# Five stores of four steps put between the last six loads in one DMA queue

## The chip, the cores and the metric

The kernel runs on the 8 NeuronCores of one Trainium2 chip, each with its own program data and no exchange between them. The metric is the device time in microseconds of the slowest core. Cores 0 to 3 are one die, 4 to 7 the other.

## The reference

For a batch of 512 and 30 fields of 128 numbers, every pair of fields (i, j) with i < j, 435 in all, has its own 128 x 128 matrix. The result of a pair is field i times its matrix, multiplied element by element with field j:

```python
pairs = np.array(list(combinations(range(F), 2)))   # F = 30
v_i = feature_emb[:, idx_i]                          # (512, 435, 128)
v_j = feature_emb[:, idx_j]
proj = jnp.einsum('bpd,ped->bpe', v_i, W)            # W: (435, 128, 128)
return proj * v_j
```

All of it is float32.

## The kernel before

The pairs are dealt over the cores so that each core needs only 14 fields (its slots 0 to 13) and computes 57 pairs, its steps 0 to 56; an eighth of one further pair, shared by all cores, comes behind the steps. Everything is held transposed: 128 partitions are the 128 numbers of a field, and the 512 columns are the batch. A core's whole input (57 matrices of 128 columns, 14 fields of 512, and the shared part) and its whole output lie in SBUF at once, in the tiles `inputs` and `results`, so no buffer is ever reused there. Only `projections`, the 8 banks of PSUM, is reused, one bank for each step in turn.

*A step.* TensorE multiplies the step's matrix with the 512 columns of field i into one bank (`pe.matmul`, line 153; the trace shows it as two weight loads and two matmul instructions, so 57 steps are 114). VectorE multiplies the bank with field j into `results` (`dve.tensor_tensor`, line 167). TensorE waits for a load once, ahead of the first step of that load (lines 149 and 150), and for VectorE to have emptied the bank of eight steps earlier (lines 151 and 152). VectorE waits for the load of field j at that field's first use (lines 164 and 165) and for the matmul. Semaphores count: `projected` the matmuls, `multiplied` the multiplies, `loaded[k]` each load by itself. Six matmuls of zeros (line 144) come ahead of step 0.

*The loads.* `LOADS` (line 54) lists 13 loads. Each brings one or two fields and the matrices of the steps that these allow; they lie side by side, so that a load is one block of columns. Loads 0 to 12 start at steps 0, 1, 3, 6, 10, 14, 19, 25, 29, 34, 39, 45 and 51. A column of 128 partitions is 512 B, which makes them 320, 640, 448, 512, 512, 576, 640, 512, 576, 576, 640, 640 and 768 KB (1 KB is 1024 B), 7360 KB in all. Loads 8 to 12 bring one field each and 5, 5, 6, 6 and 6 matrices; load 12 has the shared part too.

*The stores.* `STORES` (line 58) has 14 stores of four steps, 1024 KB each, and one of the last step and the shared part, 288 KB. Store g waits on SP until `multiplied` has reached its last step (line 135), 4, 8, 12 and so on.

*The order.* Every transfer is issued by SP, in one queue: first all 13 loads (lines 127 and 128; `load` is line 120, the DMA itself line 123), then the 15 stores in order (lines 131 to 137). At the end SP waits until all stores have landed (line 138). ACT and GpSimd issue nothing.

Of the kernel before, what the change touches and what calls it, by code (L numbers as in the profile page):

```python
# [53 lines left out]
LOADS = (  # L54
    ((0,), 1), ((1, 2), 2), ((3,), 3), ((4,), 4), ((5,), 4), ((6,), 5), ((7,), 6),
    ((8,), 4), ((9,), 5), ((10,), 5), ((11,), 6), ((12,), 6), ((13,), 6),
)
STORES = (4,) * 14 + (1,)

FIRST_MULTIPLIES = {j: t for t, (i, j) in reversed(list(enumerate(PAIRS)))}  # L60

WARM_UP = 6

# [28 lines left out]
def build(nc, in_dram, out_dram):  # L92
    with ExitStack() as ctx:  # L93
        inputs = ctx.enter_context(nc.sbuf_tensor("inputs", [DIM, INPUT_COLS], F32))
        results = ctx.enter_context(nc.sbuf_tensor("results", [DIM, RESULT_COLS], F32))
        zeros = ctx.enter_context(nc.sbuf_tensor("zeros", [DIM, DIM], F32))
        projections = ctx.enter_context(nc.psum_tensor("projections", [DIM, BANKS * BATCH], F32))
        shared_w = inputs[:, SHARED_COL:SHARED_COL + DIM]
        shared_x_i = inputs[:, SHARED_COL + DIM:SHARED_COL + DIM + SHARED_ROWS]
        shared_x_j = inputs[:, SHARED_COL + DIM + SHARED_ROWS:INPUT_COLS]  # L100
        shared_result = results[:, STEPS * BATCH:RESULT_COLS]

        loaded = [ctx.enter_context(nc.semaphore(f"loaded_{k}")) for k in range(len(LOADS))]
        warm_up_zeroed = ctx.enter_context(nc.semaphore("warm_up_zeroed"))
        projected = ctx.enter_context(nc.semaphore("projected"))
        multiplied = ctx.enter_context(nc.semaphore("multiplied"))
        stored = ctx.enter_context(nc.semaphore("stored"))

        block = ctx.enter_context(nc.Block())

        def field(s):
            return inputs[:, SLOT_COL[s]:SLOT_COL[s] + BATCH]

        def weight(t):
            return inputs[:, W_COL[t]:W_COL[t] + DIM]

        def bank(t):
            return projections[:, (t % BANKS) * BATCH:(t % BANKS + 1) * BATCH]

        def load(engine, k):  # L120
            a, b = LOAD_COL[k], LOAD_END[k]
            block_of = in_dram[DIM * a:DIM * b].rearrange("(p c) -> p c", p=DIM)
            engine.dma_start(inputs[:, a:b], block_of).then_inc(loaded[k], 16)  # L123

        @block.sync
        def _(sp):
            for k in range(len(LOADS)):
                load(sp, k)


            for g in range(len(STORES)):
                last = g == len(STORES) - 1
                a = STORE_START[g] * BATCH
                b = RESULT_COLS if last else STORE_END[g] * BATCH
                sp.wait_ge(multiplied, STEPS + 1 if last else STORE_END[g])
                block_of = out_dram[DIM * a:DIM * b].rearrange("(p c) -> p c", p=DIM)
                sp.dma_start(block_of, results[:, a:b]).then_inc(stored, 16)
            sp.wait_ge(stored, 16 * len(STORES))

        @block.tensor  # L140
        def _(pe):
            pe.wait_ge(warm_up_zeroed, 1)
            for n in range(WARM_UP):
                pe.matmul(bank(BANKS - 1)[:, 0:DIM], zeros[:, :], zeros[:, :], start=True, stop=True)  # L144

            for t, (i, j) in enumerate(PAIRS):

                assert SLOT_LOAD[i] <= W_LOAD[t]
                if t in LOAD_STEPS:
                    pe.wait_ge(loaded[W_LOAD[t]], 16)  # L150
                if t >= BANKS:
                    pe.wait_ge(multiplied, t - BANKS + 1)
                pe.matmul(bank(t), weight(t), field(i), start=True, stop=True).then_inc(projected, 1)  # L153

            pe.wait_ge(multiplied, STEPS - BANKS + 1)
            pe.matmul(bank(STEPS)[:, 0:SHARED_ROWS], shared_w, shared_x_i,  # L156
                      start=True, stop=True).then_inc(projected, 1)

        @block.vector
        def _(dve):  # L160
            dve.memset(zeros[:, :], 0.0).then_inc(warm_up_zeroed, 1)  # L161

            for t, (i, j) in enumerate(PAIRS):
                if t == FIRST_MULTIPLIES[j]:
                    dve.wait_ge(loaded[SLOT_LOAD[j]], 16)
                dve.wait_ge(projected, t + 1)
                dve.tensor_tensor(results[:, t * BATCH:(t + 1) * BATCH], bank(t), field(j),  # L167
                                  ALU.mult).then_inc(multiplied, 1)

            dve.wait_ge(projected, STEPS + 1)  # L170
            dve.tensor_tensor(shared_result, bank(STEPS)[:, 0:SHARED_ROWS], shared_x_j,  # L171
                              ALU.mult).then_inc(multiplied, 1)
# [50 lines left out]
```

## Time and profile before

| what | us |
|---|---|
| time, median of 3 runs | 73.33 (73.31 to 73.97) |
| time of the profiled execution | 73.04 |
| span of its slowest core, core 7 | 71.3 |
| spans of all cores | 69.5 to 71.3 |
| TensorE matmul busy, core 7 | 63.6 (89%) |
| TensorE weight loads busy | 28.3 (40%) |
| VectorE busy | 39.7 (56%) |
| moved by the DMA queue | 22.51 MB, 91.2% of the 16 engines' span |
| over the span | 316 GB/s (7.54 MB read, 14.97 MB written) |

The span runs from a core's first instruction to its last; the profiled execution's time has 1.7 us more around it. Busy shares are means over the whole span. An issue of a DMA on SP is shown with the time from issue to landing, that is until its semaphore had its full count; in a queue with work ahead of it that time is mostly waiting in the queue.

### The profile page before, as it was taken

The numbers are of one execution on the slowest core, as the hardware profiler recorded it, in microseconds if no ns is written. First come the engines' busy times: TensorE is split into PE (matmuls) and PEld (weight loads), VectorE is DVE, ScalarE is ACT, GpSimd is POOL, SyncE is SP. The second block draws the span as 40 slices with busy tenths as digits, with TensorE's granted clock in tenths as the row PEclk, the third lists the DMA queues.
The fourth block names the chain that finished last, engine by engine and source line by source line (L and its number), as shares of the span: only waits on it lengthen the run. The fifth ranks groups of instructions, "written<-read, shape, count | busy, mean of one in ns | idle before, by whom it ended". The sixth has DMA issues, their size and how long they took to land.

```text
span 71.3 us, 391 instructions; the slowest of 8 cores (69.5 to 71.3 us)
## 1 busy us (share of the span) xinstructions
PE 63.6 (89%) x128; PEld 28.3 (40%) x128; DVE 39.7 (56%) x59; POOL 0.2 (0%) x4
## 2 busy tenths in 40 slices
PE   4981799999999999999999999999999999999400
PEld 4930443444343443444434434344343443434100
DVE  0000345888667657656756755765765675676600
POOL 1000000000000000000000000000000000000000
PEclk9999857999888888888888888888888888888885
DMA  0998999999999999999999999999999989477394
GB/s 0 227 239 211 298 317 324 300 296 333 343 327 364 321 416 438 432 359 349 354 354 354 359 345 331 349 372 349 363 340 345 340 299 386 170 299 290 166 423 166
DMA packets 4034, 22.54 MB, mean 316 GB/s; under 512 B 448, under 2 KB 448, under 8 KB 2240
## 3 DMA queue, kind: packets, MB, share of 16 engines
q1 hardware_dynamic: 4032, 22.51, 91.2%
q14 instruction: 1, 0.01, 0.1%
q8 instruction: 1, 0.02, 0.1%
HBM read 7.54 MB, written 14.97 MB: 316 GB/s over the span
## 4 chain that ended last, share of the span: by engine, by line
PE 83%; DMA 9%; DVE 1%; SPq 1%; issue 0%; DVEq 0%
PE projections L153 83%; DMA inputs<-in_dram 9%; DVE results L167 1%; SPq L123 1%; DVEq L93 0%
## 5 line engine op out<-in xcount | busy, mean ns | idle before, releaser
L153 PE MATMUL projections<-inputs 128*128 128x512 f32 x114 | 60.5, 701 | 2.1 <-DMA inputs<-in_dram 2.1
L167 DVE TENSOR_TENSOR results<-projections,inputs 128x512 f32<-128x512 f32 x57 | 39.4, 692 | 26.8 <-PE projections L153 20.1
L153 PEld LDWEIGHTS projections<-inputs 128*128 128x128 f32 x114 | 25.3, 223 | 36.6 <-issue 32.7
L144 PE MATMUL projections<-zeros 128*128 128x128 f32 x12 | 2.9, 434 | 1.0 <-DVE zeros L161 1.0
L144 PEld LDWEIGHTS projections<-zeros 128*128 128x128 f32 x12 | 2.6, 329 | 1.0 <-DVE zeros L161 1.0
L156 PEld LDWEIGHTS projections<-inputs 128*128 128x128 f32 x2 | 0.4, 223 | 0.6 <-issue 0.6
L161 DVE MEMSET zeros<- 128x128 f32 x1 | 0.2, 165 | 0.8 <-PEq L203 0.8
L156 PE MATMUL projections<-inputs 128*128 128x64 f32 x2 | 0.4, 274 | 0.0
L171 DVE TENSOR_TENSOR results<-projections,inputs 128x64 f32<-128x64 f32 x1 | 0.2, 215 | 0.0
L203 POOL MEMSET const-bfloat16-1.0<- 128x1 bf16 x1 | 0.1, 101 | 0.0
L203 POOL MEMSET const-uint8-127<- 128x1 uint8 x1 | 0.1, 101 | 0.0
L203 POOL MEMSET const-float32-0.0<- 128x1 f32 x1 | 0.1, 98 | 0.2 <-issue 0.2
L203 POOL MEMSET const-float32-1.0<- 128x1 f32 x1 | 0.1, 98 | 0.0
## 6 DMA issues: line engine op xcount, KB each, us to landing
out_dram<-results SPq DMA_DIRECT2D x14, 1024.0 KB, 11.4
inputs<-in_dram SPq DMA_DIRECT2D x4, 640.0 KB, 15.3
inputs<-in_dram SPq DMA_DIRECT2D x3, 576.0 KB, 15.4
inputs<-in_dram SPq DMA_DIRECT2D x3, 512.0 KB, 10.1
inputs<-in_dram SPq DMA_DIRECT2D x1, 768.0 KB, 19.3
inputs<-in_dram SPq DMA_DIRECT2D x1, 448.0 KB, 7.4
inputs<-in_dram SPq DMA_DIRECT2D x1, 320.0 KB, 3.4
out_dram<-results SPq DMA_DIRECT2D x1, 288.0 KB, 3.5
```

The source lines that it names most:

```text
L123: engine.dma_start(inputs[:, a:b], block_of).then_inc(loaded[k], 16)
L144: pe.matmul(bank(BANKS - 1)[:, 0:DIM], zeros[:, :], zeros[:, :], start=True, stop=True)
L153: pe.matmul(bank(t), weight(t), field(i), start=True, stop=True).then_inc(projected, 1)
L156: pe.matmul(bank(STEPS)[:, 0:SHARED_ROWS], shared_w, shared_x_i, start=True, stop=True).then_inc(projected, 1)
L161: dve.memset(zeros[:, :], 0.0).then_inc(warm_up_zeroed, 1)
L167: dve.tensor_tensor(results[:, t * BATCH:(t + 1) * BATCH], bank(t), field(j), ALU.mult).then_inc(multiplied, 1)
L171: dve.tensor_tensor(shared_result, bank(STEPS)[:, 0:SHARED_ROWS], shared_x_j, ALU.mult).then_inc(multiplied, 1)
L203: nc = bacc.Bacc("TRN2", target_bir_lowering=False, num_devices=CORES)
```

## The change

Line 137's store becomes a function `store(g)` with the same wait and the same DMA. SP issues loads 0 to 8; behind each of the loads 8 to 12 it now issues one store, 0 to 4; then stores 5 to 14. The loads' order among themselves, the stores' order and waits, and the programs of TensorE and VectorE are as before.

```diff
--- before.py
+++ after.py
@@ -59,6 +59,9 @@
 
 FIRST_MULTIPLIES = {j: t for t, (i, j) in reversed(list(enumerate(PAIRS)))}
 
+
+FIRST_BETWEEN = 8
+
 WARM_UP = 6
 
 
@@ -124,17 +127,20 @@
 
         @block.sync
         def _(sp):
-            for k in range(len(LOADS)):
-                load(sp, k)
-
-
-            for g in range(len(STORES)):
+            def store(g):
                 last = g == len(STORES) - 1
                 a = STORE_START[g] * BATCH
                 b = RESULT_COLS if last else STORE_END[g] * BATCH
                 sp.wait_ge(multiplied, STEPS + 1 if last else STORE_END[g])
                 block_of = out_dram[DIM * a:DIM * b].rearrange("(p c) -> p c", p=DIM)
                 sp.dma_start(block_of, results[:, a:b]).then_inc(stored, 16)
+
+            for k in range(len(LOADS)):
+                load(sp, k)
+                if k >= FIRST_BETWEEN:
+                    store(k - FIRST_BETWEEN)
+            for g in range(len(LOADS) - FIRST_BETWEEN, len(STORES)):
+                store(g)
             sp.wait_ge(stored, 16 * len(STORES))
 
         @block.tensor
```

## Rows read from the trace of the kernel before

**Rows 1.** Spans of the cores: span, mean granted clock.

```profile
core 0: 70.5 us, clock 0.833
...
core 7: 71.3 us, clock 0.827
```

**Rows 2.** The chain that ended last: shares, then core 7's and core 0's long piece.

```profile
PE projections L153 83%; DMA inputs<-in_dram 9%; DVE results L167 1%; SPq L123 1%; DVEq L93 0%
...
7.53 59.01 PE projections L153 x112
...
6.94 57.42 PE projections L153 x112
```

**Rows 3.** Groups of instructions, core 7: busy, mean ns, idle before and its releaser.

```profile
L153 PE MATMUL projections<-inputs 128*128 128x512 f32 x114 | 60.5, 701 | 2.1 <-DMA inputs<-in_dram 2.1
L167 DVE TENSOR_TENSOR results<-projections,inputs 128x512 f32<-128x512 f32 x57 | 39.4, 692 | 26.8 <-PE projections L153 20.1
```

**Rows 4.** Line 123 on core 7: all 13 loads, then loads 7 and 8.

```profile
L123 SPq DMA_DIRECT2D inputs<-in_dram x13: 377/570/850, 0.7 to 8.2; - x13
...
DMA to landing us min/median/max: 3.4/13.5/19.3
...
L123 SPq DMA_DIRECT2D inputs<-in_dram x2: 661/722/782, 4.6 to 5.4; - x2
...
DMA to landing us min/median/max: 14.3/14.8/15.4
```

**Rows 5.** Line 137 on core 7: stores 0 and 1, then stores 2 and 3.

```profile
L137 SPq DMA_DIRECT2D out_dram<-results x2: 344/346/348, 12.9 to 16.3; - x2
...
DMA to landing us min/median/max: 17.2/17.2/17.2
...
L137 SPq DMA_DIRECT2D out_dram<-results x2: 332/332/332, 20.0 to 24.2; - x2
...
DMA to landing us min/median/max: 15.0/15.6/16.3
```

**Rows 6.** Line 137 on core 7: stores 11 and 12.

```profile
L137 SPq DMA_DIRECT2D out_dram<-results x2: 332/332/333, 57.8 to 62.1; - x2
...
DMA to landing us min/median/max: 3.9/4.4/5.0
```

**Rows 7.** Line 137 on core 7: stores 13 and 14, the last two.

```profile
L137 SPq DMA_DIRECT2D out_dram<-results x2: 332/332/333, 66.2 to 67.4; - x2
...
DMA to landing us min/median/max: 3.5/3.8/4.2
```

**Rows 8.** Line 137 on core 0: store 12, then stores 13 and 14.

```profile
L137 SPq DMA_DIRECT2D out_dram<-results x1: 333/333/333, 59.9 to 59.9; - x1
...
DMA to landing us min/median/max: 7.0/7.0/7.0
...
L137 SPq DMA_DIRECT2D out_dram<-results x2: 332/332/333, 64.1 to 65.2; - x2
...
DMA to landing us min/median/max: 4.5/4.7/4.8
```

**Rows 9.** Stretches of core 7: us, busy by engine, clock, DMA share, GB/s.

```profile
2.00:8.00 6.00, 3.91 (x13) 2.48 (x12) 0.49 (x1) 0.00 (x0) 1.00 0.98 246
...
8.00:16.00 8.00, 8.00 (x16) 3.42 (x15) 4.81 (x8) 0.00 (x0) 0.79 0.99 306
16.00:24.00 8.00, 8.00 (x17) 3.42 (x16) 5.57 (x9) 0.00 (x0) 0.84 1.00 338
24.00:32.00 8.00, 8.00 (x16) 3.38 (x16) 5.13 (x9) 0.00 (x0) 0.81 1.02 404
32.00:40.00 8.00, 8.00 (x16) 3.34 (x15) 5.44 (x8) 0.00 (x0) 0.81 1.01 352
```

**Rows 10.** Stretches of core 7 and of core 0: the granted clock (third from the end).

```profile
8.00:12.00 4.00, 4.00 (x7) 1.61 (x6) 1.58 (x3) 0.00 (x0) 0.57 0.99 310
...
8.00:16.00 8.00, 8.00 (x20) 3.44 (x19) 6.23 (x9) 0.00 (x0) 0.97 1.00 313
```

## The prediction

> **What bounds the kernel now.** I read the spans of the cores first: core 7 is the slowest at 71.3 us, core 0 stands at 70.5 [rows 1]. The kernel's time is that of the slowest core, so a gain on core 0 alone is worth nothing, and a loss there is free up to 0.8 us. Next the chain that ended last: TensorE holds 83% of the span, the first loads 9%, VectorE 1% [rows 2]. Piece by piece, core 7's chain is one unbroken run of 112 matmul instructions from 7.53 us, 59.01 us long [rows 2]; on core 0 the same run takes 57.42 us. TensorE itself idles 2.1 us in all, for loads, ahead of that run [rows 3]. VectorE follows: it is busy for 39.4 us and idle for 26.8, most of that waiting for TensorE [rows 3]. So from 7.5 us to the last matmul no transfer is waited for; transfers set only the first 7.5 us and what comes behind the last result.
>
> Now the queue. SP issues all 13 loads between 0.7 and 8.2 us, and the last lands 19.3 us after its issue, at 27.5 us [rows 4]. Store 0 is issued at 12.9 us and lands 17.2 us later, at 30.1 [rows 5]: it stands behind every load. Issue to landing then falls from 17.2 us (stores 0 and 1) through 15.0 (store 3) to 5.0 (store 11) and 3.9 (store 12) [rows 5, 6]. A store of 1 MB with an empty queue ahead takes 3.9 us, so core 7 has worked off its backlog by store 12. The last two stores are issued at 66.2 and 67.4 us, as their results come ready, and land after 4.2 and 3.5 us, at 70.4 and 70.9 [rows 7]. The end of core 7 is thus TensorE's end, plus VectorE, plus one store of 288 KB behind one of 1 MB. Core 0 is another case: its store 12 is issued at 59.9 us and takes 7.0 us, 3.1 more than with an empty queue, and stores 13 and 14 take 4.5 and 4.8 us [rows 8]. Core 0's tail is set partly by backlog; core 7's is not.
>
> **The change, part by part.** No instruction and no byte is added or removed. SP issues loads 0 to 8, then store 0, load 9, store 1, load 10, store 2, load 11, store 3, load 12, store 4. What changes is where five stores stand among loads 9 to 12, and that each of these loads now sits on SP behind the wait of a store for VectorE.
>
> *Issue.* Load 9 goes out when store 0 has been issued, at 12.9 + 0.35 us; load 10 behind store 1 at 16.6; load 11 behind store 2 at 20.3; load 12 behind store 3 at 24.5 [rows 5]. Before, they went out from 6.1 to 8.2 us. Behind the waiting stores nothing else stands on SP but those loads and later stores, and no other engine issues a transfer.
>
> *Landing.* One queue, worked off in order, so I count bytes. A column of 128 partitions is 512 B. Loads 0 to 8 are 4736 KB, loads 9 to 12 are 576, 640, 640 and 768 KB, a store of four steps is 1024 KB. Load 8 is issued at 5.4 us and lands 15.4 us later, at 20.8 [rows 4]. The order up to it is unchanged. Load 9 will have 6336 KB up to its end. Before, the queue stood at 4736 KB at 20.8 us and at 7360 KB at 27.5: 6336 falls at 20.8 + 6.7 x 1600/2624 = 24.9 us. Load 10 ends at 8000 KB, between 27.5 (7360) and 30.1 (8384): 29.1 us. Load 11 ends at 9664 KB, between store 1's landing (9408 KB, 16.3 + 17.2 = 33.5) and store 2's (10432 KB, 20.0 + 16.3 = 36.3): 34.2 us. Load 12 ends at 11456 KB, exactly where store 3 landed: 24.2 + 15.0 = 39.2 us [rows 5]. These loads land some 3 to 12 us later than before (load 12: 39.2 against 27.5).
>
> *When they are needed.* Load 9 is first used by step 34, load 10 by 39, load 11 by 45, load 12 by 51. Store 3 (step 15 done) is issued at 24.2 us, store 11 (step 47) at 57.8: 33.6/8 = 4.2 us for a store, 1.05 for a step [rows 5, 6]. A step's matmul starts one matmul of 1.05 and one multiply of 0.7 us ahead of its result. Step 35 is done at 24.2 + 5 x 4.2 = 45.2 us, so step 34's matmul starts at 45.2 - 1.05 - 1.75 = 42.4; step 39's at 49.4 - 1.75 = 47.7; step 45's at 57.8 - 2.1 - 1.75 = 53.9; step 51's at 62.1 - 1.75 = 60.3. Against landings at 24.9, 29.1, 34.2 and 39.2 the slack is 17.5, 18.6, 19.7 and 21.1 us. Cost 0; TensorE's own work hides it.
>
> The rows show that slack without any rule. The Trainium skill, "DMA: Bandwidth & Descriptors", section "Rules for kernel authors", says to issue a DMA early and to wait on it late; that rule speaks against holding four loads back, and by it the sum would get worse. By this trace load 12 is there 33 us before its use now and would still be 21 us before it, so it agrees with the rule only for loads without such slack.
>
> *Does the queue ever run dry?* When store 3 is issued at 24.2 us, 9664 KB have been issued, and by the count above the queue reaches that only at 34.2 us. The engines keep their backlog of 10 us, so no transfer time is lost. Cost 0.
>
> *The first microseconds.* SP no longer issues from 6.1 to 8.8 us. TensorE's long run starts at 7.53 us, when load 1 is in [rows 2], and the queue moved 246 GB/s from 2 to 8 us, while loads were being issued, against 306 from 8 to 16 [rows 9]. If the issues themselves slow the engines, 1.4 us of the wait (6.1 to 7.5) would run up to 1 - 246/306 = 20% quicker: 0.3 us. At the other end, 0; below nothing there is no reason for it. The first loads of a queue just starting are the likelier cause of the 246, so I take 0.1 us of gain.
>
> *The rate of mixed traffic.* It isn't shown directly. Loads alone ran at 306 and 338 GB/s, stores alone at 352, and 24 to 32 us, where the last loads and the first stores meet, at 404 [rows 9]. Bounds: 306 below, 404 above. The stretch from load 8's end to store 3's end was 6720 KB (6.88 MB) in 39.2 - 20.8 = 18.4 us, 374 GB/s. At 404 it would take 17.0 us, 1.4 us less; at 306, 22.5 us, 4.1 more. The nearest row is 24 to 32, so I expect the backlog to shrink by about 1 us. On core 7 that is worth nothing, as its backlog is gone before the tail: at most store 13's 4.2 - 3.9 = 0.3 us. On core 0 it can be up to 4.8 - 3.5 = 1.3 us, which does not count, as core 0 isn't the slowest.
>
> *The sum.* The profiled execution took 73.04 us with its span of 71.3, so 1.7 us lie around the span. 73.04 + 0 - 0.1 - 0 = 72.9. The median of the runs shown, 73.33, is 0.29 above that execution, so I predict 73.2 us.
>
> The Trainium skill, "HBM Reference", section "Specifications (TRN2)", gives an effective 358 GB/s per core with both cores of a pair active. The trace's 404 over 8 us is above it, so this stretch doesn't agree; were mixed traffic held to 358, the stretch would take 6.88/0.358 = 19.2 us, 0.8 us longer than now.
>
> **Rivals.**
>
> *A. Faster: an early stall goes, and with it a slow clock.* Core 7 ran from 8 to 12 us at a granted clock of 0.57 of full, that is mostly at the lower level of 1.2 GHz, after TensorE had idled 2.1 us for loads [rows 3]; core 0 had 0.97 from 8 to 16 us [rows 10], and its run is 59.01 - 57.42 = 1.6 us shorter. If quieter issue brings loads 1 and 2 in a little sooner, cores such as 7 keep their clock and end about as core 0 does. Core 0's own tail then counts, and a drained queue shortens it. The slowest core would fall from 71.3 to about 70.4, and the time to 73.33 - 0.9 = 72.4 us. For it: the 246 GB/s. Against: load 9 goes out only 1.4 us before load 1 is in, and what decides the dip looks like chance from core to core.
>
> *B. Slower: loads and stores in turn slow each other.* Then the backlog grows where they alternate, from 20.8 us on, and core 0 pays, as its backlog lasts to the end. It decides from a loss of 0.8 us on core 0, that is if the 18.4 us become over 19.2, below 358 GB/s by core 7's count. At the 338 of 16 to 24 us the stretch takes 20.4 us, 2.0 more: core 0 at 72.5, 1.2 over 71.3, and a time of 74.5 us. At 306 it is 4.1 more, core 0 at 74.6 and the time at 76.6. Against it stands the 404 where both kinds met.
>
> *C. Slower: a held-back load starves TensorE.* Each us that load 9 lands after 42.4 us is one on the chain. Even at 306 GB/s load 12 lands at 20.8 + 22.5 = 43.3 us, 17 us ahead of its need. To cost 1%, 0.7 us, load 9 would have to land 18 us later than I count; the time would be 74.0 and more.
>
> *D. Nothing moves at all,* as the queue has a backlog in any order: this ends as the forecast does, at 73.3, and only the landings tell it apart.
>
> **How the numbers follow.** Forecast, with D: 0.72. A: 0.16, B: 0.10, C: 0.02. A measurement of this kernel can tell about 1% (0.7 us) from no change. The runs of before lie from 73.04 to 73.97, so the likeliest case alone spans 72.8 to 73.9. A adds the side down to 72.3; of B, the milder half up to 74.4 is taken in, and the rest left out with C. Faster by over 1%: 0.16; within 1%: 0.72; slower: 0.12.
>
> **What would show it.** Right: load 12 lands between 36 and 40 us; TensorE waits for loads only before about 9 us, some 2 us in all; core 7's run of matmuls is again 57 to 59 us; core 0's store 12 takes clearly under 7.0 us from issue to landing; the last two stores of the slowest core land after about 4 and 3.5 us. Wrong: a wait of line 153's matmuls for inputs behind 40 us (C); under 358 GB/s from 20 to 40 us with longer landings of stores 12 to 14 (B); no core with a clock near 0.57 from 8 to 12 us and a slowest span near 70.4 (A).

## The result: slower, and the profile after

The changed kernel takes 76.01 us (4 runs, 75.33 to 76.22) against 73.65 for the kernel before (4 runs, 73.31 to 74.19): a ratio of 1.029, interval 1.024 to 1.035. The forecast was 73.2 us and no change, the range ended at 74.4. The profiled execution took 76.22 us.

The spans of the cores (span, mean granted clock), which answer to [rows 1]:

```profile
core 0: 72.9 us, clock 0.916
...
core 3: 74.4 us, clock 0.911
...
core 7: 72.3 us, clock 0.892
```

The chain that ended last and its long piece on core 3, now the slowest ([rows 2]), and the group of line 159's matmuls, line 153 before ([rows 3]):

```profile
PE projections L159 69%; DMA inputs<-in_dram 8%; DVE results L173 1%; SPq L126 1%; DVEq L96 0%
...
7.28 51.38 PE projections L159 x112
...
L159 PE MATMUL projections<-inputs 128*128 128x512 f32 x114 | 53.4, 631 | 1.3 <-DMA inputs<-in_dram 1.3
```

TensorE has one unbroken run again, and it waits only 1.3 us for loads: no held-back load starves it. But the run ends at 7.28 + 51.38 = 58.7 us, 8 us earlier than core 7's before (7.53 + 59.01 = 66.5), and the span is 3.1 us longer. The end no longer hangs on TensorE. The stretches of core 3, with columns as in [rows 9], say what it hangs on:

```profile
8.00:16.00 8.00, 8.00 (x14) 3.15 (x13) 3.62 (x6) 0.00 (x0) 1.00 1.00 314
16.00:24.00 8.00, 8.00 (x20) 3.60 (x19) 6.57 (x10) 0.00 (x0) 1.00 1.02 344
24.00:32.00 8.00, 8.00 (x20) 3.55 (x19) 6.40 (x10) 0.00 (x0) 1.00 1.03 285
32.00:40.00 8.00, 8.00 (x20) 3.48 (x19) 6.42 (x10) 0.00 (x0) 1.00 1.01 299
40.00:48.00 8.00, 8.00 (x20) 3.61 (x19) 6.50 (x10) 0.00 (x0) 1.00 1.00 385
```

Over each stretch up to 24 us the queue moves as much as before. From 24 to 40 us, where loads and stores alternate, it moves 285 and 299 GB/s against 404 and 352; within single microseconds it falls to half:

```profile
20.00:21.00 1.00, 1.00 (x4) 0.42 (x3) 0.78 (x2) 0.00 (x0) 1.00 0.92 178
25.00:26.00 1.00, 1.00 (x4) 0.52 (x3) 0.73 (x2) 0.00 (x0) 1.00 0.95 176
26.00:27.00 1.00, 1.00 (x4) 0.43 (x3) 0.70 (x2) 0.00 (x0) 1.00 0.92 208
```

The DMA share stays at 1.0: the engines are never idle, each packet takes longer. GB/s over 16 times the share is what one busy engine moves: 285/(16 x 1.03) = 17 B/ns, against 404/(16 x 1.02) = 25 before. Load 12, then stores 13 and 14, from issue to landing on core 3:

```profile
L126 SPq DMA_DIRECT2D inputs<-in_dram x1: 442/442/442, 24.6 to 24.6; - x1
...
DMA to landing us min/median/max: 20.0/20.0/20.0
...
L136 SPq DMA_DIRECT2D out_dram<-results x2: 332/332/332, 58.5 to 59.5; - x2
...
DMA to landing us min/median/max: 13.2/13.9/14.5
```

Load 12 lands at 44.6 us (39.2 was worked out), and the last two stores, issued by 59.5 us, stand in the queue for 13 to 14.5 us and land by 74.0; before they took 4.2 and 3.5 us on core 7 [rows 7].

### The profile page after: what moved, and what is told of

Its sections match the earlier page's. It is cut to its first block, busy times and chain, and to the rows that moved or that the text cites. A ratio compares the mean times of both kernels' runs of the same rounds, so it can differ in the third digit from the quotient of the medians.

```text
span 74.4 us, 391 instructions; the slowest of 8 cores (72.0 to 74.4 us)
## 1 busy us (share of the span) xinstructions
PE 56.4 (76%) x128; PEld 25.8 (35%) x128; DVE 39.7 (53%) x59; POOL 0.2 (0%) x4
## 4 chain that ended last, share of the span: by engine, by line
PE 69%; DMA 8%; DVE 1%; SPq 1%; issue 0%; DVEq 0%
PE projections L159 69%; DMA inputs<-in_dram 8%; DVE results L173 1%; SPq L126 1%; DVEq L96 0%
## 5 line engine op out<-in xcount | busy, mean ns | idle before, releaser
L159 PE MATMUL projections<-inputs 128*128 128x512 f32 x114 | 53.4, 631 | 1.3 <-DMA inputs<-in_dram 1.3
L159 PEld LDWEIGHTS projections<-inputs 128*128 128x128 f32 x114 | 22.8, 202 | 31.4 <-issue 28.3
L162 PEld LDWEIGHTS projections<-inputs 128*128 128x128 f32 x2 | 0.4, 190 | 0.5 <-issue 0.5
## 6 DMA issues: line engine op xcount, KB each, us to landing
out_dram<-results SPq DMA_DIRECT2D x1, 288.0 KB, 14.5
```

## The experiments

Each run is compared with the kernel before on its own chip, and there were three chips, so ratios can be set side by side and times can't. On the first the kernel before took 73.84 us (the kernel before again, one store between loads, one block, loads in a second queue). On the second it took 72.94 us (two stores between loads, the last load behind four stores, four loads behind one, the held block) and 72.92 in a later series (half stores, stores in a second queue, both held, copies). On the third it took 73.71 us, in one run (reads, loads held back with no store ahead).

**The kernel before again.** No edit.

> The kernel before, unchanged, profiled anew. Its first profile had a granted TensorE clock of 0.81 of full from about 16 us on, while the changed kernel's has 1.00 up to the end of the matmuls, from a stretch on in which both kernels have the same queue. Theory 'the chip': the clock belongs to the execution or the chip, not to the change; then this profile may well show 1.00, TensorE done by about 58 us, and the time still 73 to 74 us, because the queue needs 70 us in any case (5 stores landed at 42.3 us, 9.73 MB left at 352 GB/s are 27.6 us, so 69.9). Theory 'the change': the interleaved queue gave the clock back; then 0.81 again, TensorE done at 66 us. Ratio 1.00 in both.

73.7 us, ratio 0.998 (0.995 to 1.002). Core 7, the slowest: its long piece, three stretches, and stores 13 and 14:

```profile
8.24 50.78 PE projections L153 x112
...
24.00:32.00 8.00, 8.00 (x20) 3.61 (x19) 6.50 (x10) 0.00 (x0) 1.00 1.02 403
32.00:40.00 8.00, 8.00 (x20) 3.46 (x20) 6.50 (x10) 0.00 (x0) 1.00 1.02 350
40.00:48.00 8.00, 8.00 (x20) 3.58 (x19) 6.34 (x10) 0.00 (x0) 1.00 1.01 351
...
L137 SPq DMA_DIRECT2D out_dram<-results x2: 333/333/333, 58.9 to 59.9; - x2
...
DMA to landing us min/median/max: 10.1/10.8/11.6
```

The clock doesn't come from the change: here the old kernel too has 1.00 where its first profile had 0.81, TensorE is done at 59.0 us, and the time is nearly the same. Whether it goes with the execution or with the chip isn't shown; the mean clock of the kernel before was 0.89 to 0.93 in 25 runs on this chip and 0.87 to 0.88 in 13 on the next. The last stores wait 10.1 and 11.6 us in the queue. The old kernel has two bounds within a microsecond of each other (spans of 71.3 and 71.9 us): TensorE where the clock is 0.81, the queue where it is 1.00. With the queue as the bound, nothing of a slower queue is hidden.

**One store between loads, then two.** `FIRST_BETWEEN = 11`, then 10, instead of 8. A turn is a place in the queue where a load follows a store; the change has four.

> Only one store stands between loads (store 0 between loads 11 and 12). The change cost 2.4 us (73.65 to 76.01) with four turns from a store back to a load and 2624 KB of loads behind stores. Theory 'turns' (a fixed cost for each turn from stores back to loads): a quarter, 0.6 us, 74.2. Theory 'bytes' (each load byte that moves among stores costs): 768/2624, 0.7 us, 74.3. Theory 'any mix breaks the fast stretch' (the 404 GB/s where loads end and stores begin is lost as soon as they are mixed at all): the full 2.4 us, 76.0.

> The change begun two loads later: stores 0, 1 and 2 behind loads 10, 11 and 12, so two turns (loads 11 and 12 behind stores). With one turn of this kind the time was that of before, with four it was 2.4 us more. A cost for each turn beyond what is hidden: 0.6 to 1.0 us, 74.6. All or nothing with the loads' lateness: 0 or 2.4.

One turn (load 12 behind store 0): 73.85 us, ratio 1.000 (0.997 to 1.003). Two turns: 73.48 us on the second chip, 1.007 (1.002 to 1.011). Four turns: 1.029. So the cost grows, but not by a fixed amount for each turn, and neither 0.6 nor 0.7 us came for the first. The slow stretch is there all the same with one turn (core 4, 24 to 34 us):

```profile
24.00:26.00 2.00, 2.00 (x6) 0.88 (x5) 1.58 (x3) 0.00 (x0) 1.00 1.17 382
26.00:28.00 2.00, 2.00 (x6) 0.83 (x5) 1.59 (x3) 0.00 (x0) 1.00 0.90 202
28.00:30.00 2.00, 2.00 (x6) 0.95 (x5) 1.67 (x3) 0.00 (x0) 1.00 0.99 406
30.00:34.00 4.00, 4.00 (x10) 1.71 (x9) 3.17 (x6) 0.00 (x0) 1.00 1.03 426
```

2 us at 202 GB/s stand beside 6 us at over 400, so what the turn costs the fast stretches about it give back: by 48 us the eight cores have moved 15.3 MB on average, against 15.4 in the kernel before on this chip and 14.6 in the change.

**The same stores and loads in one block.**

```diff
-            for k in range(len(LOADS)):
+            for k in range(FIRST_BETWEEN + 1):
                 load(sp, k)
-                if k >= FIRST_BETWEEN:
-                    store(k - FIRST_BETWEEN)
-            for g in range(len(LOADS) - FIRST_BETWEEN, len(STORES)):
+            for g in range(4):
+                store(g)
+            for k in range(FIRST_BETWEEN + 1, len(LOADS)):
+                load(sp, k)
+            for g in range(4, len(STORES)):
                 store(g)
```

> The same four stores stand ahead of the same last four loads, but as one block: loads 0 to 8, stores 0 to 3, loads 9 to 12, stores 4 to 14. One turn from stores back to loads instead of four, the same 2624 KB of loads behind stores. Loads 9 to 12 are issued at about 24.5 us and land by about 42 us, so TensorE may have to wait a little for load 9 only if the rate falls far. Theory 'turns': 0.6 us over before, 74.2. Theory 'bytes': 2.4 us, 76.0.

76.57 us, ratio 1.039 (1.034 to 1.043): one turn costs more than the change's four, so "turns" falls. The stretches of core 2:

```profile
20.00:24.00 4.00, 4.00 (x11) 1.75 (x10) 3.23 (x6) 0.00 (x0) 1.00 1.02 406
24.00:26.00 2.00, 2.00 (x6) 0.91 (x5) 1.67 (x3) 0.00 (x0) 1.00 1.04 336
26.00:32.00 6.00, 6.00 (x15) 2.66 (x14) 4.83 (x8) 0.00 (x0) 1.00 1.03 193
```

From 26 to 32 us only stores 2 and 3 are left ahead of load 9 (store 1 landed at 25.5; store 2 lands at 30.8, store 3 at 35.1 us, load 9 at 35.9), and they move 193/(16 x 1.03) = 12 B/ns an engine; the same stores in the kernel before ran at 22 (352/(16 x 1.01), [rows 9]). So stores slow before the loads behind them move. The trace bears this out by the packets' sizes, 8192 B for a store and 4608 B for load 9: between 26 and 30 us 783 of the eight cores' 788 data packets are those of stores. From 30 us on the odd cores do move load 9, which the expectation for the held block below overlooks. "Bytes" had foretold the size (76.0), but the first experiment speaks against a proportion.

**Other mixes of the same parts.** Load 12 alone behind four stores; all four loads behind store 0; half as many store bytes (`STORES = (2,) * 5 + (4,) * 11 + (2, 1)`) in the change.

> Loads 0 to 11, stores 0 to 3, load 12, stores 4 to 14: one turn, 768 KB of loads behind four stores (with one store in front of the same load the time was that of before). If the cost goes with the load bytes behind: as with one store in front, within 0.4 us of before. If it goes with the store bytes in front (the block's slow stores 2 and 3): 1.5 us or more over before, 75.3.

> Loads 0 to 8, store 0, loads 9 to 12, stores 1 to 14: one turn, 2624 KB of loads behind one store. If the cost goes with the load bytes behind: near the change's 2.4 us, 76. If it goes with the store bytes that wait in front of loads, or with each store in front: a quarter or less of it, below 74.5.

> The change with stores of two steps (512 KB) behind loads 8 to 12 instead of four; later stores are of four steps again. As many turns, half the store bytes between. Theory 'turns': the loss stays at 2.4 us. Theory 'store bytes ahead of loads': half of it or less, 1.2 us. Theory 'load bytes behind stores' (one store ahead of all four loads cost 2.1 us, as much as the change): it stays at 2 us or more.

73.84 us, ratio 1.015 (1.009 to 1.020); 75.03 us, 1.028 (1.021 to 1.036); 73.94 us, 1.015 (1.004 to 1.026). Both quantities count. For load 12, four stores in front instead of one cost 1.5% instead of nothing; for four stores in front, four loads behind instead of one cost 3.9% instead of 1.5%. With all four loads behind it, a single store costs 2.8%, as much as the change with its four turns. The sizes are rough, as these three ran on the second chip, and the runs with one store, the block and no edit on the first. With half the store bytes and as many turns the loss is about half; the intervals of the two touch, and this edit also makes two stores more and shifts the ends of all later ones by two steps.

The slow stretch shows in the first of the three as well, on core 3 from 31 to 35 us, where stores 2 and 3 stand ahead of load 12 and move 205/(16 x 1.05) = 12 B/ns an engine:

```profile
31.00:35.00 4.00, 4.00 (x9) 1.58 (x9) 2.77 (x4) 0.00 (x0) 0.81 1.05 205
```

**A second queue.** In the first run ACT issues loads 9 to 12 behind the waits that they have in the change, and SP the rest; in the second SP issues all loads at once and ACT all stores. ACT's part of the first edit:

```diff
+@block.scalar
+def _(act):
+    for k in range(FIRST_BETWEEN + 1, len(LOADS)):
+        act.wait_ge(multiplied, STORE_END[k - FIRST_BETWEEN - 1])
+        load(act, k)
```

> Loads 9 to 12 are issued by ACT, in its own queue, each behind the same wait for VectorE as in the change (4, 8, 12, 16 steps); SP issues loads 0 to 8 and all stores. Theory 'order in one queue' (a DMA engine that has a load behind a store in its queue finishes the one before it begins the other, and pays at each turn): two queues let it go on with the other, and the loss shrinks to under 1 us, below 74.6. Theory 'the mix itself' (reads and writes at the same time slow each other, wherever they are queued): the loss stays at 2 us or more, 75.7 to 76.5.

> All 13 loads on SP at once as before, all 15 stores on ACT, each when its results are ready. Loads and stores mix from 13 us on in two queues. With loads 9 to 12 in a second queue the time was that of before. Theory 'order in one queue costs, the mix does not': the time is again within 0.7 us of before, or lower, down to 72, if the 26 B/ns a packet that both kinds show where they first meet holds for longer. Theory 'the mix itself costs': 2 us or more over before, as with the change.

Ratios 0.999 (0.995 to 1.003) and 1.009 (1.004 to 1.014). The first issues the same loads as late as the change, among the same stores, at no cost. Its queues do dip, as core 5 shows, but less deep, and fast stretches follow; by 48 us the cores have moved 15.3 MB on average, the change 14.6:

```profile
26.00:28.00 2.00, 2.00 (x6) 0.90 (x5) 1.52 (x3) 0.00 (x0) 1.00 1.02 280
28.00:32.00 4.00, 4.00 (x11) 1.75 (x10) 3.32 (x5) 0.00 (x0) 1.00 1.00 323
32.00:34.00 2.00, 2.00 (x6) 0.91 (x5) 1.51 (x3) 0.00 (x0) 1.00 1.04 272
34.00:38.00 4.00, 4.00 (x11) 1.75 (x10) 3.33 (x5) 0.00 (x0) 1.00 0.98 402
```

The second mixes both kinds for over 16 us and loses some 0.7 us; core 4 from 20 to 36 us:

```profile
20.00:36.00 16.00, 16.00 (x34) 6.78 (x33) 11.16 (x17) 0.00 (x0) 0.87 1.02 321
```

Mixed traffic in two queues runs at 321 GB/s, between loads alone (306 and 338) and stores alone (352) [rows 9]. The order in one queue costs, lateness doesn't, and the mix itself little.

**Loads held back.** As the block, but `sp.wait_ge(stored, 16 * 4)` ahead of load 9; in the second run also `sp.wait_ge(loaded[12], 16)` ahead of store 4.

> As the block of four stores ahead of four loads, but SP waits until the four stores have landed before it issues load 9. In the block run stores 0 and 1 landed at 22.6 and 25.5 us and stores 2 and 3 only at 30.8 and 35.1, at 11 to 15 B/ns for a packet instead of 21, while no core was moving a load yet; SP issued loads 9 to 12 from 24.8 us. Theory 'loads queued behind' (a store slows while a load stands behind it in the same queue): now stores 2 and 3 land near 28.5 and 31.5 us at full rate, and the loss is the 2 us or so in which the queue is empty. Theory 'burst' (after a burst of stores the memory itself is slow): stores 2 and 3 land near 31 and 35 us again, whatever stands behind them, and the time goes above 77.

> As the held block, and SP also waits until load 12 has landed before it issues store 4. In the held block run the stores ahead of the wait ran at full rate (packets at 22 to 23 B/ns), but loads 11 and 12, with stores 4 to 6 queued behind them, fell to 13 to 16 B/ns from 36 to 39 us, against 20 for loads at the start. Theory 'opposite kind queued behind': now no packet slows, the loads keep about 20 B/ns to their end and land within 9 us of their issue. Theory 'memory after writes': they slow as before, 13 to 16 B/ns, with nothing behind them. The time itself is long, about 77 to 79 us, for the queue is empty twice.

76.69 us, ratio 1.051 (1.045 to 1.058), for the first edit, and 76.95 us, one run, for the second: the empty queue costs more than it saves. The second run's core 2, while stores 0 to 3 run:

```profile
20.00:22.00 2.00, 2.00 (x5) 0.89 (x4) 1.21 (x2) 0.00 (x0) 0.81 1.03 434
22.00:26.00 4.00, 4.00 (x9) 1.63 (x8) 2.64 (x5) 0.00 (x0) 0.81 1.01 367
26.00:28.00 2.00, 2.00 (x6) 0.92 (x5) 1.39 (x3) 0.00 (x0) 0.91 0.97 393
```

With no load behind them the four stores keep 367 to 434 GB/s to the last landing, where the block fell to 193 for stores 2 and 3. "Burst" falls. The loads gave no clean answer. Core 4, 35 to 39 us:

```profile
35.00:37.00 2.00, 2.00 (x6) 0.95 (x5) 1.67 (x3) 0.00 (x0) 1.00 1.05 277
37.00:39.00 2.00, 2.00 (x6) 0.82 (x5) 1.60 (x3) 0.00 (x0) 1.00 0.96 215
```

That is 16 and 14 B/ns against 19 for loads at the start [rows 9], with nothing queued behind them.

**Copies, then reads, in the place of the loads.** All 13 loads in front; behind store 3 three transfers of 640 KB into spare columns, work added to the kernel: first copies from SBUF, then reads of HBM. The three transfers, copies against reads:

```diff
             for n in range(3):
-                sp.dma_start(spare[:, n * 1280:(n + 1) * 1280], inputs[:, n * 1280:(n + 1) * 1280]).then_inc(copied, 16)
+                block_of = in_dram[DIM * 1280 * n:DIM * 1280 * (n + 1)].rearrange("(p c) -> p c", p=DIM)
+                sp.dma_start(spare[:, n * 1280:(n + 1) * 1280], block_of).then_inc(copied, 16)
```

> All loads in front as in the kernel before, and behind store 3 three copies of 640 KB inside SBUF (added work, 1.97 MB more for each core), then stores 4 to 14. Theory 'reads of HBM behind writes of HBM': the copies read no HBM, so stores 2 and 3 stay at 21 to 22 B/ns a packet. Theory 'any other kind of transfer behind in the queue': stores 2 and 3 fall to 11 to 15 B/ns, as they did ahead of loads. Time about 5 us over before for the added bytes (1.97 MB at some 400 GB/s), in the second case 2 us more.

> As the run with three copies inside SBUF behind store 3, but the three transfers of 640 KB read HBM into the same spare columns (added work again, the same bytes in the same place). There stores 2 and 3 kept 21 to 22 B/ns a packet. Theory 'reads of HBM behind writes of HBM': stores 2 and 3 now fall to 11 to 15 B/ns, and the time is 2 us or so above the 76.9 us of the copies, less what the copies' own transfer took longer. Rival 'these columns or loads 9 to 12 themselves': no fall.

76.92 us and 82.97 us, one run each on two chips, with 72.92 and 73.71 before. Core 0 of the run with copies:

```profile
29.00:31.00 2.00, 2.00 (x6) 0.85 (x5) 1.67 (x3) 0.00 (x0) 0.95 1.01 418
31.00:33.00 2.00, 2.00 (x5) 0.89 (x4) 1.35 (x3) 0.00 (x0) 0.81 1.01 356
33.00:35.00 2.00, 2.00 (x5) 0.86 (x4) 1.21 (x3) 0.00 (x0) 0.81 1.03 344
35.00:37.00 2.00, 2.00 (x5) 0.81 (x5) 1.35 (x3) 0.00 (x0) 0.84 0.99 354
```

Core 0 of the run with reads:

```profile
29.00:31.00 2.00, 2.00 (x6) 0.95 (x5) 1.67 (x3) 0.00 (x0) 1.00 1.01 422
31.00:33.00 2.00, 2.00 (x6) 0.88 (x5) 1.58 (x3) 0.00 (x0) 1.00 1.02 348
33.00:35.00 2.00, 2.00 (x6) 0.83 (x5) 1.59 (x3) 0.00 (x0) 1.00 1.11 266
35.00:37.00 2.00, 2.00 (x6) 0.95 (x5) 1.67 (x3) 0.00 (x0) 1.00 1.07 184
37.00:39.00 2.00, 2.00 (x6) 0.87 (x5) 1.59 (x3) 0.00 (x0) 1.00 0.96 170
```

Same place, same bytes, same stores ahead. With copies behind them the stores keep 344/(16 x 1.03) = 21 B/ns; with reads of HBM behind them they fall to 184/(16 x 1.07) = 11. The chip isn't the reason: on the chip of the copies, stores 2 and 3 ahead of load 12 fell to 205 GB/s (above). The fall was as forecast; the time was not. The copies cost 4.0 us over their chip's kernel before and the reads 9.3 over theirs, so 5.3 us more and not the 2 that I had expected.

**Loads held back with no store ahead.**

> Loads 9 to 12 held back until 20 steps are done, about 28 us, with no store ahead of them and none behind: SP issues loads 0 to 8, waits, issues loads 9 to 12, waits until load 12 has landed, and then issues the stores. Behind four stores that had landed, loads 11 and 12 moved at 16 B/ns a packet from 36 to 39 us, against 20 for loads at the start. Theory 'reads after writes': without writes before them they keep 20 B/ns to their end and land within 9 us of the first one's issue. Theory 'these loads, or this time' (their addresses, or the compute beside them): they fall to 16 B/ns again. The time is long, 77 us and more, for the queue stands empty for some 8 us.

85.46 us, one run, 73.71 before. It did not tell: the cores fell out of step, each moving its loads at another time. Core 0, whose loads came first, reached 415 GB/s from 28 to 30 us; core 1 had 276 from 30 to 32:

```profile
28.00:30.00 2.00, 2.00 (x6) 0.95 (x5) 1.50 (x4) 0.00 (x0) 1.00 1.04 415
```

```profile
30.00:32.00 2.00, 2.00 (x6) 0.81 (x5) 1.67 (x3) 0.00 (x0) 1.00 1.05 276
```

The second is 16 B/ns, as slow as behind stores, though no store had run yet on any core. So that loads slow because of the writes before them isn't shown.

## Why the prediction was wrong, point by point

- *When the loads land and are needed.* The direction held, the landings were late: load 12 at 44.6 us on core 3, not 39.2. Its first matmul starts at 53.3 us there, so 8.7 us of slack were left instead of 21.1, as TensorE ran faster too; it was enough, and TensorE's waits for loads were 1.3 us. Rival C did not come. The Trainium skill, "DMA: Bandwidth & Descriptors", section "Rules for kernel authors", says to issue a DMA early; the run with the second queue issues these loads as late as the change and loses nothing, so it isn't the late issue that costs here.
- *The queue never runs dry.* It held: the DMA share is 1.0 from 16 to 48 us.
- *The rate of mixed traffic* is the step that failed. I bounded it by 306 and 404 GB/s and took the upper row, as loads and stores meet there. That row shows one passage from loads to stores, the cheap direction. Loads behind stores appear nowhere in the profile before, and that order ran at 285 to 299 over 8 us, and at 176 to 208 within single microseconds, below my lower bound. I expected the backlog to shrink by 1 us; it grew. From 24 to 48 us core 3 moved 8 x (285 + 299 + 385) = 7.75 MB, and core 7 of the kernel before again, where the queue is the bound too, 8 x (403 + 350 + 351) = 8.83. Core 3 had been 0.2 MB ahead at 24 us, so some 0.8 MB are missing; at 351 GB/s these are 2.4 us, and the span grew from 71.9 to 74.4. Against the first profile's 71.3 it grew by 3.1, but there TensorE was the bound.
- *What a slower queue is worth on the slowest core* is a second step that failed. I read core 7's tail as free of backlog, and it was, at a clock of 0.81. In the same kernel at 1.00 the last stores wait 10 to 12 us on the slowest core. The slack that I gave the queue was one execution's.
- *The first microseconds.* The 0.1 us gained can't be told from the spread, and core 3's run began at 7.28 us.
- *Rival A* did not come. From 8 to 12 us cores 2, 4 and 7 of the changed kernel still had clocks of 0.61 to 0.63. TensorE's early end at 58.7 us came with a clock that the kernel before had as well, and it gained nothing, as the queue was the bound.
- *Rival B* was what happened, in mechanism, stretch and price (74.5 to 76.6 us), though not on core 0 alone: every core's span grew, and core 3 was the slowest. Its chance of 0.10 was too low, and the range took in only its milder half. By the figure of the Trainium skill, "HBM Reference", section "Specifications (TRN2)", 358 GB/s per core, I had estimated 0.8 us more for this stretch; the trace's 285 and 299 went well below that.

What is shown: stores slow to about half their rate while reads of HBM stand behind them in the same queue, and they don't when those are held back or are copies inside SBUF. With the same loads, as late, in a second queue the dips are shallower and no time is lost. Open is what in the DMA engines or the memory does this, and whether it would happen on a core that runs alone, as in every run all eight cores had this order at the same time. Open too is why the loads behind stores are slow, and how the loss depends on the sizes: one store before one load cost nothing, one before four 2.8%, four before one 1.5%, four before four 3.9%.

## What to carry to other kernels

In one queue that is busy throughout, let loads stand together and stores behind them; where a load must come late, put it in another queue than the stores, which here cost nothing where one queue cost 2.9%. A transfer's rate in an order that the profile doesn't show has no lower bound in the rows of other orders: give the unfavourable side a real share of the chance. And profile a kernel more than once before calling an engine its bound: here a second bound lay within 1% and took over at the higher clock.

## What the runs showed of the hardware

- Stores ahead of reads of HBM in one queue ran at 11 to 12 B/ns an engine at their slowest, on all three chips; stores ahead of stores or copies at 21 to 22, and the first stores behind loads at up to 426/(16 x 1.03) = 26.
- One kernel had a granted clock of 0.81 from 24 to 48 us in one profile and 1.00 in another, with spans of 71.3 and 71.9 us.
- Transfers that overlap in two queues ran at 321 GB/s over 16 us, between loads alone (306 and 338) and stores alone (352); they dip too, core 2 of the first of these runs to 228 GB/s from 26 to 28 us, but not for 6 us at 193 as in the single queue.
